# Wide softmax attention: the products of two pairs of heads in one group behind every second pair's jobs

## The chip, the cores and the metric

The kernel runs on one core of one Trainium2 chip. The metric is the device time of one execution in microseconds (us); the time of the kernel before is the median of three runs. Stretches of the trace are given in us from the span's start.

## The reference, cut to what matters

Eight layers run one after the other on x (16 batches of 112 rows, 256 wide) with a context of 375 rows per batch. The layer changed here is the wide cross-attention (L2_xattn, 16 heads of 64):

```python
q = (xn @ w_q).reshape(B, SQ, NUM_HEADS, DIM_HEAD)
kv = context @ w_kv
k, v = jnp.split(kv, 2, axis=-1)
...
scores = jnp.einsum('bqhd,bkhd->bhqk', q * SCALE, k)
attn = jax.nn.softmax(scores, axis=-1)
out = jnp.einsum('bhqk,bkhd->bqhd', attn, v).reshape(B, SQ, INNER)
out = out @ w_out + b_out
return out * jnp.tanh(gate[0])
```

The result is added to x. A narrow softmax attention (L3_xattn, 16 heads of 16, with a mask) comes later; the same function of the kernel makes both, with the switch `wide`.

## The kernel before, in words

`softmax_attention` walks over 16 batches. A batch `b` has 16 heads, taken in pairs, `pair` = 0, 2, ... 14 ("pair 6" is heads 6 and 7). Each engine has its own program, and semaphores tie them together. The first and the last two batches are written out; the others run in a hardware loop of two batches per turn.

TensorE's order in one pair (`body` in the tensor block, L1269) is:

- **S**, `scores` (L1217): two score matmuls of 375 columns, one per head, each into its own bank (`s_ps`, two banks in all). S of a pair waits until the exponentials of the pair before are done (`exp_done`, L1225), since they read the same two banks.
- **T**, `turn_p` (L1235): the probabilities of two heads four heads back (`LT = 4`) are transposed, six instructions.
- **the jobs** of this pair's two slots (`slots`, L804): projections for the next batch (K0 to K7, Q0, Q1, V0 to V5), the transposes of x for the batch after that (X), and the output projection of the batch before (Y). In the wide form slots 0 to 15 hold K0, K1, K2, K3, K4, K5 with K6, K7, nothing, Q0, Q1, Y, V0, V1 with V2, V3, V4 with V5, X. So pair 6 has the one job K7, pair 2 has K2 and K3, and pair 14 has V4, V5 and X.
- **P**, `products` (L1246): probabilities times V for two heads six heads back (`LP = 6`), 6 matmuls, each head into its own 64 columns of the array.

Every fp32 matmul is two records in the trace, so S shows x4, P of two heads x12, a K job x4.

ScalarE's order in one pair (`body`, L1041) is: exponential of the even head, evacuation of the jobs of the even slot (`job`, L990), exponential of the odd head, evacuation of the jobs of the odd slot. Behind pair 6 it takes the second half of the previous batch's output out of PSUM, behind pair 14 the first half of its own (`take_o`, L1027). VectorE takes the row minima of the scores (`lowest`, L1088), reciprocals, and copies transposed probabilities out of PSUM (`take_pt`, L1108); in pair 10 it also does the residual sum. GpSimd multiplies the probabilities by the reciprocals. The rings of probabilities and transposed probabilities are eight heads deep (`RP = 8`).

Of the kernel before, what the change touches and what calls it, by code (L numbers as in the profile page):

```python
# [21 lines left out]
H = 16  # L22
# [16 lines left out]
class Chain:  # L39
# [5 lines left out]
    def step(self, instruction):  # L45
        self.n += 1
        instruction.then_inc(self.sem, 1)
        return instruction
# [732 lines left out]
def softmax_attention(core, pre, wide):  # L781
# [11 lines left out]
    SIDE = 128 // VC  # L793
# [14 lines left out]
        slots = [[K[0]], [], [K[1]], [], [Q[0]], [], [Z], [], [V[0]], [], [Y], [], [V[1]], [], [X], []]  # L808
    order = [j for jobs in slots for j in jobs]
    LT = 4 if wide else 2  # L810
    LP = 6
    RP = 8
    J = len(order)
    assert J % 2 == 0
# [8 lines left out]
    with ExitStack() as ctx:  # L823
# [52 lines left out]
        def exists(b):  # L876
            return not isinstance(b, int) or 0 <= b < NB
# [17 lines left out]
        def behind(b, head, lag):  # L895

            return (b, head - lag) if head >= lag else (b - 1, H + head - lag)
# [8 lines left out]
        def slot_jobs(run, b, h, head, kinds):  # L906
            for kind, i in slots[head]:
                of = b + OF[kind]
                if kind in kinds and exists(of):
                    run(kind, i, b, of, (h + OF[kind]) % 2)  # L910

        with nc.Block() as block:
# [66 lines left out]
            def _(act):  # L979
# [47 lines left out]
                def take_o(b, w):  # L1027

                    act.wait_ge(pv_out, b * H + (8 * w + 8 if wide else H))
                    after(act, out["y"] if wide else done["z"], b)  # L1030
                    act.activation((onT if wide else o_sb)[:, 4 * w:4 * w + 4, :], o_ps[:, w if wide else 0, 0:4 * S].rearrange(
                        "p (c s) -> p c s", c=4), ACT.Copy).then_inc(done["o"], 1)

                def exponential(b, h, head):
                    act.wait_ge(low_done, b * H + head + 1)
                    after(act, t_out, b * H + head - RP + 1)
                    src = s_ps[head % 2][0:S, 0, 0:SK] if wide else ssb[:, head % 4, :]
                    act.activation(p_sb[:, head % RP, :], src, ACT.Exp, bias=least[:, h, head:head + 1],  # L1038
                                   scale=-1.0, accum_out=sums[:, h, head:head + 1]).then_inc(exp_done, 1)

                def body(b, h):  # L1041
                    for head in range(0, H, 2):
                        exponential(b, h, head)
                        slot_jobs(job, b, h, head, "kqvx")
                        exponential(b, h, head + 1)
                        slot_jobs(job, b, h, head + 1, "kqvx")
                        if head == (LP if wide else 2) and exists(b - 1):
                            take_o(b - 1, NO - 1)
                        if wide and head == 8 + LP:
                            take_o(b, 0)  # L1050
                projections(job)
                each_batch(act, body)
                take_o(NB - 1, NO - 1)

# [119 lines left out]
            def _(pe):  # L1174
# [42 lines left out]
                def scores(b, h, pair):  # L1217
                    if pair == 0:
                        pe.wait_ge(done["k"], made("k", b, NK - 1))
                        if wide:  # L1220
                            pe.wait_ge(done["q"], made("q", b, NQ - 1))
                        else:
                            pe.wait_ge(q_ready, b + 1)

                    after(pe, exp_done if wide else low_done, b * H + pair)  # L1225
                    for n in (pair, pair + 1):
                        r = half(n)
                        if wide:
                            q, k = qt[r, h, n // 2, :], kt_sb[r, h, n // 2, :]
                        else:  # L1230
                            q, k = qbd[r, h, n // HG, n % HG // 2, :], kt_sb[r, h, n // HG, :]
                        m = pe.matmul(s_ps[n % 2][0:S, 0, 0:SK], q, k, start=True, stop=True)  # L1232
                    m.then_inc(s_out, 2)

                def turn_p(b, h, head):  # L1235
                    if not wide:
                        pe.wait_ge(exp_done, b * H + head + 1)
                    elif head % 2 == 0:
                        pe.wait_ge(norm_done, b * H // 2 + head // 2 + 1)
                    after(pe, pt_done, b * H + head - 1)  # L1240
                    for kt in range(KT):
                        m = pe.transpose(pt_ps[head % 2][0:KP, 0, kt * S:(kt + 1) * S],  # L1242
                                         p_sb[:, head % RP, kt * KP:(kt + 1) * KP], ident[0:S, 0:S])
                    m.then_inc(t_out, 1)

                def products(b, h, head):  # L1246

                    pe.wait_ge(pt_done, b * H + head + SIDE)
                    if head == 0:
                        pe.wait_ge(done["v"], made("v", b, NV - 1))  # L1250
                    if wide and head % 8 == 0:
                        after(pe, done["o"], 2 * b - 1 + head // 8)
                    if not wide and head == 0:
                        after(pe, done["o"], b)
                    chunk = head // SIDE
                    for kt in range(KT):
                        for n in range(SIDE):
                            m = pe.matmul(o_ps[n * VC:(n + 1) * VC, chunk // 4, chunk % 4 * S:(chunk % 4 + 1) * S],  # L1258
                                          v_sb[:, h, kt, head_at(head + n), :], pt_sb[:, (head + n) % RP, kt, :],
                                          start=(kt == 0), stop=(kt == KT - 1))  # L1260
                    m.then_inc(pv_out, SIDE)

                def trail(b, h, head, lag, step):

                    at, t = behind(b, head, lag)
                    if exists(at):
                        step(at, h if head >= lag else 1 - h, t)

                def body(b, h):  # L1269
                    for pair in range(0, H, 2):  # L1270
                        scores(b, h, pair)
                        trail(b, h, pair, LT, turn_p)
                        trail(b, h, pair + 1, LT, turn_p)
                        slot_jobs(job, b, h, pair, "kqvxyz")
                        slot_jobs(job, b, h, pair + 1, "kqvxyz")
                        if (pair - LP) % SIDE == 0:
                            trail(b, h, pair, LP, products)
                pe.wait_ge(w_in, NLOADS * 16)
                if not wide:
                    for c in range(OC):  # L1280
# [4 lines left out]
                pe.wait_ge(xn_done, 1)  # L1285
                projections(job)
                each_batch(pe, body)
                for head in range(LT):
                    turn_p(NB - 1, 1, H + head - LT)
                for head in range(10 if wide else 12, H, SIDE):  # L1290
                    products(NB - 1, 1, head)
                if not wide:
                    job("z", 0, NB, NB - 1, 1)
# [944 lines left out]
def program(nc, ins, out):  # L2238
# [15 lines left out]
    3: shared_experts,  # L2254
    7: ternary_ffn,
    4: lambda core: softmax_attention(core, "L2_xattn", True),
    6: lambda core: softmax_attention(core, "L3_xattn", False),
}

# [101 lines left out]
```

## Time and profile before

| | |
|---|---|
| median of 3 runs | 3405.26 us (3404.11 to 3409.8) |
| the profiled execution's own time | 3406.88 us |
| its span | 3404.9 us |
| wide softmax attention, first S to last output projection | about 1426 to 2177 us |
| one batch of it, in the steady part | 47.62 us |
| mean granted TensorE clock over the span | 0.878 of full speed |

The profile shows one execution. The share of busy time of an engine is a mean over eight layers; what the change is worth is read from the wide attention alone, where TensorE is busy in nearly every slice. The idle time written in brackets behind a row of the timeline is counted from the modelled end of the instruction before, and a start-to-start difference between two rows is the firmer number.

### The profile page before, as it was taken

What the parts mean: (1) busy time and instruction counts of PE and PEld (TensorE: products, weight loads), DVE (VectorE), ACT (ScalarE), POOL (GpSimd) and SP (SyncE); (2) the same over time, 40 slices, a digit from 0 to 9 for tenths busy, and PEclk for the clock granted to TensorE, in tenths of its full rate; (3) what the DMA queues carried; (4) which work ended last, traced back from release to release, by engine and by line L of the source; (5) the groups of instructions that cost most, each with busy time, mean ns of one, the idle gap of its engine ahead of it and who ended that gap; (6) DMA issues with size and microseconds to landing.
All of it is one profiled execution on the core that took longest, in us unless ns stands there. A gap on an engine that the chain in (4) does not pass through costs nothing. (4 is left out here: it accounts for less than half of the span.)

```text
span 3404.9 us, 48975 instructions
## 1 busy us (share of the span) xinstructions
PE 2571.2 (76%) x15414; PEld 1780.1 (52%) x15414; DVE 1525.1 (45%) x5311; ACT 1089.5 (32%) x2415; POOL 621.5 (18%) x739
## 2 busy tenths in 40 slices
PE   3775249999478699699999999619996199997232
PEld 3664237777334355356665666418885066665121
DVE  5887612222334443333333333411111666766877
ACT  3443001111079501244444444202221055554121
POOL 0000030000322000144444444330002211111000
PEclk8888569999789889899999999759998599999555
DMA  2111033221121100100000000135553100000000
GB/s 70 45 45 53 29 136 102 78 74 51 50 71 63 51 0 0 65 10 10 5 9 9 9 9 0 66 103 178 184 173 110 53 28 20 24 21 26 0 0 22
DMA packets 62522, 174.60 MB, mean 51 GB/s; under 512 B 13531, under 2 KB 32760, under 8 KB 52952
## 3 DMA queue, kind: packets, MB, share of 16 engines
q1 hardware_dynamic: 52344, 148.58, 13.2%
q0 software_dynamic: 10080, 24.79, 2.3%
q8 instruction: 52, 0.85, 0.1%
q14 instruction: 46, 0.38, 0.0%
HBM read 143.98 MB, written 29.36 MB: 51 GB/s over the span
## 5 line engine op out<-in xcount | busy, mean ns | idle before, releaser
L2131 PE MATMUL L_ffne_up<-L_ffne_xT,L_ffne_wu 128*128 128x280 f32 (+1 forms) x1696 | 406.6, 399 | 23.8 <-DVE L_ffne_xT L2057 15.5
L2131 PEld LDWEIGHTS L_ffne_up<-L_ffne_xT,L_ffne_wu 128*128 128x128 f32 x1696 | 325.6, 193 | 95.2 <-ACT L_ffne_hT L2044 17.5
L1094 DVE TENSOR_REDUCE L_xattn_least<-L_xattn_s 112x1 f32<-112x375 f32 x256 | 128.4, 543 | 440.3 <-PE L_xattn_s L1232 440.3
L948 POOL TENSOR_SCALAR L_xattn_p<-L_xattn_p,L_xattn_rec 112x375 f32<-112x375 f32 x256 | 313.2, 1231 | 0.0
L2117 PE MATMUL L_ffne_dn<-L_ffne_wd,L_ffne_hT 128*128 128x256 f32 (+1 forms) x1312 | 288.1, 379 | 1.6 <-issue 1.6
L1242 PEld LDWEIGHTS L_xattn_pt<-ident,L_xattn_p 112*125 112x125 f32 x1536 | 191.4, 189 | 152.5 <-issue 108.7
L2117 PEld LDWEIGHTS L_ffne_dn<-L_ffne_wd,L_ffne_hT 128*128 128x128 f32 (+1 forms) x1312 | 241.1, 184 | 44.3 <-issue 2.4
L1242 PE MATMUL L_xattn_pt<-ident,L_xattn_p 112*125 112x112 f32 x1536 | 243.3, 291 | 7.6 <-POOL L_xattn_p L948 7.4
L1111 DVE COPY L_xattn_pt<-L_xattn_pt 125x336 f32<-125x336 f32 x512 | 232.7, 495 | 6.4 <-PE L_xattn_pt L1242 6.2
L1183 PE MATMUL L_xattn_job<-L_xattn_ctxT,L_xattn_wk 128*128 128x375 f32 x640 | 221.7, 486 | 1.8 <-ACT L_xattn_xt L1021 0.9
L1194 PE MATMUL L_xattn_job<-L_xattn_wv,L_xattn_ctxT 128*125 128x512 f32 (+1 forms) x576 | 220.1, 523 | 2.1 <-ACT L_xattn_v L1014 0.7
L1038 ACT ACTIVATE L_xattn_p<-L_xattn_s,L_xattn_least 112x375 f32<-112x375 f32 x256 | 145.7, 570 | 188.4 <-DVE L_xattn_least L1094 188.4
L1038 ACT ACTIVATE L_xattn_p<-L_xattn_ssb,L_xattn_least 112x375 f32<-112x375 f32 x256 | 154.4, 603 | 141.3 <-DVE L_xattn_least L1100 134.4
L2020 POOL DMA_DIRECT2D L_ffn_ybuf<-L_ffne_y x82 | 43.8, 535 | 720.0 <-DVE L_ffne_y L2069 405.6
L1100 DVE CUSTOM_DVE_ANT_0 L_xattn_ssb<-L_xattn_s,L_xattn_hide 112x375 f32<-112x375 f32 x256 | 130.8, 544 | 90.4 <-issue 90.4
L2042 ACT ACTIVATE L_ffne_sg<-L_ffne_up 128x280 f32<-128x280 f32 x128 | 51.6, 403 | 349.2 <-PE L_ffne_up L2131 349.2
L2044 ACT ACTIVATE L_ffne_hT<-L_ffne_up,L_ffne_b 128x256 f32<-128x256 f32 x168 | 79.2, 473 | 233.6 <-PE L_ffne_up L2131 231.2
L1258 PE MATMUL L_xattn_o<-L_xattn_pt,L_xattn_v 125*64 125x112 f32 (+1 forms) x3072 | 152.9, 267 | 0.6 <-DVE L_xattn_pt L1111 0.6
L946 POOL TENSOR_TENSOR pool_tick<-ident 1x1 f32<-1x1 f32 x128 | 23.4, 183 | 700.3 <-DVE L_xattn_rec L1106 700.3
L1258 PEld LDWEIGHTS L_xattn_o<-L_xattn_pt,L_xattn_v 125*64 125x64 f32 (+1 forms) x3072 | 110.3, 124 | 76.1 <-issue 56.9
L2087 DVE TENSOR_TENSOR L_ffne_hT<-L_ffne_sg,L_ffne_up 128x280 f32<-128x280 f32 x128 | 57.1, 446 | 205.2 <-ACT L_ffne_sg L2042 205.2
L1183 PEld LDWEIGHTS L_xattn_job<-L_xattn_ctxT,L_xattn_wk 128*128 128x128 f32 x640 | 115.9, 193 | 62.9 <-issue 2.5
(326 smaller groups left out, 4122.7 us busy)
## 6 DMA issues: line engine op xcount, KB each, us to landing
L_ffne_wd<-in_L_ffn_down SPq DMA_DIRECT2D x29, 1024.0 KB, 4.8
L_ffne_wu<-in_L_ffn_up SPq DMA_DIRECT2D x21, 1024.0 KB, 5.5
L_ffne_wu<-in_L_ffn_up SPq DMA_DIRECT2D x8, 2048.0 KB, 7.7
L_xattn_ctxT<-in_ctxT SPq DMA_DIRECT2D x32, 375.0 KB, 3.1
fa_ctxT<-in_ctxT SPq DMA_DIRECT2D x16, 375.0 KB, 6.3
fa_rows<-in_ctx_rows SPq DMA_DIRECT2D x16, 375.0 KB
ta_kT<-in_ctxT SPq DMA_DIRECT2D x16, 375.0 KB
ta_ctxr<-in_ctx_rows SPq DMA_DIRECT2D x16, 375.0 KB
```

Of the source, the lines that this page charges most:

```text
L948: p = pool.tensor_scalar(p_sb[:, head % RP, :], p_sb[:, head % RP, :], rec[:, h, head:head + 1], None, ALU.mult)
L1038: act.activation(p_sb[:, head % RP, :], src, ACT.Exp, bias=least[:, h, head:head + 1], scale=-1.0, accum_out=sums[:, h, head:head + 1]).th ...
L1094: dve.tensor_reduce(low, s, AX.X, ALU.min).then_inc(low_done, 1)
L1100: dve.tensor_tensor_reduce(out=ssb[:, head % 4, :], in0=s, in1=hide[:, h, :], scale=1.0, scalar=3e38, op0=ALU.add, op1=ALU.min, accum_out= ...
L1111: dve.tensor_copy(pt_sb[:, head % RP, :, :], pt_ps[head % 2][0:KP, 0, 0:KT * S].rearrange("p (k s) -> p k s", k=KT)).then_inc(pt_done, 1)
L1183: m = pe.matmul(ps[:, 0, 0:SK], wk[:, c, i * 128:(i + 1) * 128], ctxT[:, h, c, :], start=(c == 0), stop=(c == DC - 1))
L1194: m = pe.matmul(ps[0:KP, 0, n * VW:(n + 1) * VW], ctxT[:, h, c, kt * KP:(kt + 1) * KP], wv[:, c, w * VW:(w + 1) * VW], start=(c == 0), sto ...
L1242: m = pe.transpose(pt_ps[head % 2][0:KP, 0, kt * S:(kt + 1) * S], p_sb[:, head % RP, kt * KP:(kt + 1) * KP], ident[0:S, 0:S])
L1258: m = pe.matmul(o_ps[n * VC:(n + 1) * VC, chunk // 4, chunk % 4 * S:(chunk % 4 + 1) * S], v_sb[:, h, kt, head_at(head + n), :], pt_sb[:, ( ...
L2044: act.activation(hT[:, h, f, q * RH:(q + 1) * RH], src, ACT.Gelu, bias=b1[:, h, f:f + 1]).then_inc(h_done, 1)
L2117: m = pe.matmul(dn_ps[i][0:TR, 0, 0:D], hT[:, h, f, t * TR:(t + 1) * TR], wd[:, h, f, :], start=(f == 0), stop=(f == FC - 1))
L2131: m = pe.matmul(up_ps[s % RING][k][:, 0, 0:RH], wu[:, h, c, k * FF + f * 128:k * FF + (f + 1) * 128], xT[:, h, c, q * RH:(q + 1) * RH], st ...
```

## The change

In the wide form P is no longer issued for two heads in every pair, but for four heads in every second pair: at pairs 0, 4, 8 and 12, for the heads 8 to 5 back (`LP` is 8 there). Pairs 2, 6, 10 and 14 have no P. ScalarE's conditions, which used `LP`, get the numbers that they had, and the tail of the last batch has four P left instead of three. The narrow form has `SIDE = 4` and `LP = 6` as before, and its order is unchanged.

```diff
-    LP = 6
+    LP = 8 if wide else 6
...
-                        if head == (LP if wide else 2) and exists(b - 1):
+                        if head == (6 if wide else 2) and exists(b - 1):
                             take_o(b - 1, NO - 1)
-                        if wide and head == 8 + LP:
+                        if wide and head == 14:
                             take_o(b, 0)
...
-                        if (pair - LP) % SIDE == 0:
-                            trail(b, h, pair, LP, products)
+                        if (pair - LP) % 4 == 0:
+                            for head in range(pair, pair + 4, SIDE):
+                                trail(b, h, head, LP, products)
...
-                for head in range(10 if wide else 12, H, SIDE):
+                for head in range(8 if wide else 12, H, SIDE):
                     products(NB - 1, 1, head)
```

TensorE's order before, second batch, from the jobs of pair 4 to P of pair 8 (L1183 is a K job, L1258 is P, L1232 is S, L1242 is T, L1189 is a Q job; the counts are matmuls, half of the trace's records):

```order
L1183 MATMUL L_xattn_job<-L_xattn_ctxT,L_xattn_wk 128x375 x6
L1258 MATMUL L_xattn_o<-L_xattn_pt,L_xattn_v 64x112 x6
L1232 MATMUL L_xattn_s<-L_xattn_kt,L_xattn_qt 112x375 x2
L1242 MATMUL L_xattn_pt<-ident,L_xattn_p 125x112 x6
L1183 MATMUL L_xattn_job<-L_xattn_ctxT,L_xattn_wk 128x375 x2
L1258 MATMUL L_xattn_o<-L_xattn_pt,L_xattn_v 64x112 x6
L1232 MATMUL L_xattn_s<-L_xattn_kt,L_xattn_qt 112x375 x2
L1242 MATMUL L_xattn_pt<-ident,L_xattn_p 125x112 x6
L1189 MATMUL L_xattn_job<-L_xattn_xt,L_xattn_wq 128x112 x16
L1258 MATMUL L_xattn_o<-L_xattn_pt,L_xattn_v 64x112 x6
```

The same place now:

```order
L1183 MATMUL L_xattn_job<-L_xattn_ctxT,L_xattn_wk 128x375 x6
L1258 MATMUL L_xattn_o<-L_xattn_pt,L_xattn_v 64x112 x12
L1232 MATMUL L_xattn_s<-L_xattn_kt,L_xattn_qt 112x375 x2
L1242 MATMUL L_xattn_pt<-ident,L_xattn_p 125x112 x6
L1183 MATMUL L_xattn_job<-L_xattn_ctxT,L_xattn_wk 128x375 x2
L1232 MATMUL L_xattn_s<-L_xattn_kt,L_xattn_qt 112x375 x2
L1242 MATMUL L_xattn_pt<-ident,L_xattn_p 125x112 x6
L1189 MATMUL L_xattn_job<-L_xattn_xt,L_xattn_wq 128x112 x16
L1258 MATMUL L_xattn_o<-L_xattn_pt,L_xattn_v 64x112 x12
```

Behind the job of pair 6 (the K job x2) S of pair 8 now follows directly; P stands twice as long behind pairs 4 and 8.

The other end of the pattern, from pair 14 to pair 0 of the next batch (L1194 is a V job, L1200 is X), as one piece of the difference:

```order
 L1194 MATMUL L_xattn_job<-L_xattn_wv,L_xattn_ctxT 125x512 x4
 L1200 MATMUL L_xattn_job<-ident,L_xattn_xn 128x112 x2
-L1258 MATMUL L_xattn_o<-L_xattn_pt,L_xattn_v 64x112 x6
 L1232 MATMUL L_xattn_s<-L_xattn_kt,L_xattn_qt 112x375 x2
 L1242 MATMUL L_xattn_pt<-ident,L_xattn_p 125x112 x6
 L1183 MATMUL L_xattn_job<-L_xattn_ctxT,L_xattn_wk 128x375 x4
-L1258 MATMUL L_xattn_o<-L_xattn_pt,L_xattn_v 64x112 x6
+L1258 MATMUL L_xattn_o<-L_xattn_pt,L_xattn_v 64x112 x12
```

P of pair 14 went behind the jobs of pair 0, and X is followed by S. ScalarE, VectorE, GpSimd and the DMA queues issue what they issued before, in the same order.

## Rows read from the trace of the kernel before

**Rows 1.** The page's 40 slices: TensorE busy tenths, and its granted clock in tenths.
```profile
PE   3775249999478699699999999619996199997232
...
PEclk8888569999789889899999999759998599999555
```

**Rows 2.** One steady batch: window, us, busy PE, PEld, DVE, ACT, POOL, PEclk, DMA.
```profile
1631.21:1678.83 47.62, 46.90 (x283) 28.86 (x283) 17.75 (x48) 19.82 (x53) 20.92 (x25) 1.00 0.03 8
```

**Rows 3.** TensorE's groups by line, 13 steady batches; idle us before, and releaser.
```profile
L1232 PE MATMUL L_xattn_s<-L_xattn_kt,L_xattn_qt 64*112 64x375 f32 x416 | 92.4, 521 | 9.5 <-ACT L_xattn_p L1038 9.5
```

**Rows 4.** TensorE's timeline from pair 14 to pair 8: start us, us, instructions.
```profile
1705.17 0.80 PE L1258 MATMUL L_xattn_o<-L_xattn_pt,L_xattn_v 125*64 125x112 f32 x12
1706.29 0.89 PE L1232 MATMUL L_xattn_s<-L_xattn_kt,L_xattn_qt 64*112 64x375 f32 x4 [0.32 <-ACT L_xattn_p L1038]
...
1715.41 0.80 PE L1258 MATMUL L_xattn_o<-L_xattn_pt,L_xattn_v 125*64 125x112 f32 x12
1716.13 0.89 PE L1232 MATMUL L_xattn_s<-L_xattn_kt,L_xattn_qt 64*112 64x375 f32 x4
...
1722.32 0.89 PE L1232 MATMUL L_xattn_s<-L_xattn_kt,L_xattn_qt 64*112 64x375 f32 x4
...
1723.88 1.44 PE L1183 MATMUL L_xattn_job<-L_xattn_ctxT,L_xattn_wk 128*128 128x375 f32 x4
1725.25 0.80 PE L1258 MATMUL L_xattn_o<-L_xattn_pt,L_xattn_v 125*64 125x112 f32 x12
1726.45 0.89 PE L1232 MATMUL L_xattn_s<-L_xattn_kt,L_xattn_qt 64*112 64x375 f32 x4 [0.40 <-ACT L_xattn_p L1038]
```

**Rows 5.** ScalarE's timeline, same stretch: exponentials (L1038) of heads 15, 3, 7; K7 (L997).
```profile
1705.58 0.57 ACT L1038 ACTIVATE L_xattn_p<-L_xattn_s,L_xattn_least 112x375 f32<-112x375 f32 x1
...
1714.63 0.57 ACT L1038 ACTIVATE L_xattn_p<-L_xattn_s,L_xattn_least 112x375 f32<-112x375 f32 x1
...
1725.36 0.48 ACT L997 ACTIVATE L_xattn_kt<-L_xattn_job 128x375 f32<-128x375 f32 x1 [0.78 <-PE L_xattn_job L1183]
1725.74 0.57 ACT L1038 ACTIVATE L_xattn_p<-L_xattn_s,L_xattn_least 112x375 f32<-112x375 f32 x1
```

**Rows 6.** TensorE's timeline in the narrow attention: a K job before S, and before P.
```profile
2851.70 1.44 PE L1183 MATMUL L_xattn_job<-L_xattn_ctxT,L_xattn_wk 128*128 128x375 f32 x4
2853.07 0.89 PE L1232 MATMUL L_xattn_s<-L_xattn_kt,L_xattn_qbd 64*112 64x375 f32 x4
...
2854.80 1.44 PE L1183 MATMUL L_xattn_job<-L_xattn_ctxT,L_xattn_wk 128*128 128x375 f32 x4
2856.17 0.78 PE L1258 MATMUL L_xattn_o<-L_xattn_pt,L_xattn_v 125*32 125x112 f32 x24
```

**Rows 7.** The P of pair 0, its 5th and its 11th instruction, by two timelines of 0.01 us.
```profile
1710.73 0.36 PE L1258 MATMUL L_xattn_o<-L_xattn_pt,L_xattn_v 125*64 125x112 f32 x4
...
1711.02 0.27 PE L1258 MATMUL L_xattn_o<-L_xattn_pt,L_xattn_v 125*64 125x112 f32 x2
```

**Rows 8.** VectorE's timeline at the end of pair 10: residual's last step, minima of pair 12.
```profile
1739.71 0.17 DVE L104 TENSOR_SCALAR mv<-mv 112x2 f32 x1 [0.16 <-DVE mv L103]
1740.89 1.00 DVE L1094 TENSOR_REDUCE L_xattn_least<-L_xattn_s 112x1 f32<-112x375 f32 x2 [1.00 <-PE L_xattn_s L1232]
```

**Rows 9.** TensorE's timeline in the last batch: T, T in the tail, the last products.
```profile
2146.10 0.91 PE L1242 MATMUL L_xattn_pt<-ident,L_xattn_p 112*125 112x112 f32 x6 [1.07 <-POOL L_xattn_p L948]
...
2165.33 1.60 PE L1242 MATMUL L_xattn_pt<-ident,L_xattn_p 112*125 112x112 f32 x6 [1.16 <-POOL L_xattn_p L948]
...
2169.43 3.26 PE L1258 MATMUL L_xattn_o<-L_xattn_pt,L_xattn_v 125*64 125x112 f32 x36
```

**Rows 10.** Busy us of PE, PEld, DVE, ACT, POOL, then PEclk, in three stretches of the last batch.
```profile
2145.00:2155.00 10.00, 7.53 (x61) 5.46 (x60) 5.88 (x15) 4.09 (x13) 8.69 (x10) 1.00 0.01 2
...
2160.00:2165.00 5.00, 2.52 (x22) 1.58 (x22) 2.69 (x8) 2.18 (x7) 4.81 (x6) 1.00 0.00 0
2165.00:2172.60 7.60, 6.30 (x48) 5.71 (x48) 2.03 (x4) 0.00 (x0) 2.84 (x4) 0.55 0.00 0
```

## The prediction

> **What bounds the kernel now.** I read the slices of the page first. The layer that the change touches is the stretch from about 1426 to 2177 us, where TensorE shows nines in every slice and the clock is full [rows 1]. Then one batch alone: in 47.62 us TensorE is busy 46.90 us, while VectorE, ScalarE and GpSimd stand at 18 to 21 us [rows 2]. So TensorE's own stream sets the time here, and every us that the stream becomes longer or shorter in a batch counts some 15 times. What TensorE waits for in the steady part is one thing: in 13 batches S is held 9.5 us by an exponential and by nothing else of size [rows 3]. The timeline shows where: once at pair 8 and once at pair 0 of each batch, 26 times in all, with 0.40 and 0.32 us in brackets [rows 4].
>
> By starts the waits are a bit longer. Where nothing is waited for, S starts 0.72 us after P (1715.41 to 1716.13). Behind pair 6 it starts 1.20 us after P (1725.25 to 1726.45) and behind pair 14 1.12 us after (1705.17 to 1706.29). The waits are 0.48 and 0.40 us [rows 4]. ScalarE's rows tell why. Its order in pair 6 is exponential 6, evacuation of K7, exponential 7; K7 is the only job of that pair, so its evacuation begins at 1725.36, when TensorE is already in P, and exponential 7 begins at 1725.74. S of pair 8 starts 0.71 us after that exponential's start. In pair 14 the evacuation of V5 stands before exponential 15, which begins at 1705.58, and S follows 0.71 us later again [rows 5, 4]. So behind these two pairs S is set by a chain that starts at the end of a job: job, evacuation, exponential, S. P runs in the shadow of that chain.
>
> **The change part by part.** The arithmetic is the same; 12 records of P leave pairs 2, 6, 10 and 14 and stand behind those of pairs 4, 8, 12 and 0.
>
> What a pair gains that loses its P. A K job of four records followed directly by S takes 1.37 us from start to start (2851.70 to 2853.07), and followed by P it takes 1.37 us too (2854.80 to 2856.17) [rows 6]. In the wide form K7 before P takes the same 1.37 us (1723.88 to 1725.25) [rows 4]. So S can stand where P stood, and what falls away is P's start to S's start, 0.72 us, provided S is not held.
>
> What a pair pays that gets a second P. Between the 5th and the 11th record of a P lie 0.29 us (1710.73 to 1711.02), six records, so the stream costs 0.048 us per record and 12 more cost 0.58 us [rows 7]. The rest of the 0.72 us, 0.14 us, is entry and exit of the group, paid once. A second P is nowhere traced behind a first in the steady part; the bounds are 0.58 us, if it streams on, and 0.72 us, if it pays entry and exit again. I take 0.58, since its wait, for heads copied two pairs earlier, has long been met, and nothing else stands between the two.
>
> That entry and exit cost is a drain between shapes of the array. The Trainium skill, TensorEngine Tiling (Array Packing), Key Properties, says that changing the tiling mode, not merely the tile, drains TensorE; S uses 64 rows, P uses 64 columns, the jobs the whole array. The trace agrees with the 0.14 us above. By that rule alone each merged group is a gain, and that is the second rival below.
>
> Now each pair that loses its P:
>
> - Pair 2: exponential 3 begins at 1714.63, so S of pair 4 is allowed 0.71 us later, at 1715.34. TensorE is ready for it at 1715.41, P's old place [rows 5, 4]. The gain is the full 0.72 us, with 0.07 us to spare.
> - Pair 10: Y is not ScalarE's and V0 stands behind exponential 11, so no exponential is held. VectorE's residual ends at 1739.88, and the minima of pair 12 would begin at 1740.89 − 0.72 = 1740.17, still behind it [rows 8]. The gain is 0.72 us.
> - Pair 6: exponential 7 does not move relative to K7, so S of pair 8 stays 2.57 us behind K7's start (1723.88 to 1726.45) whether P stands there or not [rows 4, 5]. The gain is nothing; the wait grows from 0.48 to 1.20 us.
> - Pair 14: the same behind V5. The gain is nothing; the wait grows from 0.40 to 1.12 us.
>
> So one batch pays 4 × 0.58 = 2.32 us and gains 2 × 0.72 = 1.44 us: 0.88 us more. Put another way, two P that stood for free in a wait have been moved to places where TensorE has nothing to wait for.
>
> Other waits keep their order. Copies of transposed probabilities need the ring slot of eight heads back, whose P now stands at least two pairs before them; both `take_o` find their last P at pairs 4 and 12, as before. I cost these at nothing, with the cover of those pairs (over 4 us each, 1722.32 to 1726.45 being a short one [rows 4]); GpSimd's 20.92 us per batch leave it the same room [rows 2].
>
> Edges. Batch 0 has no P at pairs 0 to 4; it pays at pairs 8 and 12 and gains at pair 10: 1.16 − 0.72 = 0.44 us. Batches 1 to 14 pay 14 × 0.88 = 12.3 us. The last batch has no K, Q, V or X jobs and is held by exponentials and GpSimd; there P moves inside waits. Its tail, though, issues 36 records of P at the end, at about half clock (3.26 us, clock 0.55, the lower level of 1.2 GHz), and will issue 48: 12 × 3.26/36 = 1.1 us more, or 0.6 us if the clock is back by then [rows 9, 10]. I take 1.1.
>
> The sum is 0.44 + 12.3 + 1.1 = 13.8 us. On the profiled execution, 3406.88 us (span 3404.9 and about 2 us around it), that makes 3420.7 us; on the median of the three runs, 1.6 us lower, 3405.26 + 13.8 = 3419.0 us, which is 0.4% slower. A difference of 0.2%, 6.8 us, is about what a measurement of this kernel can tell from none.
>
> **The rivals.** First, *the saved drains decide* (faster). If the chain behind pairs 6 and 14 gave way, so that S followed the job there as it does in pair 2, a batch would pay 2.32 and gain 4 × 0.72 = 2.88 us, 0.56 us less: 15 × 0.56 = 8.4 us, and 3397 us or a little above. This is what the rule of the skill named above gives by itself. Against it: S needs exponential 7, and that instruction stands behind K7's evacuation in ScalarE's own order, which is not changed [rows 5]. The point that decides is what pairs 6 and 14 give back each: with 0.44 us each the batch is even, with 0.72 us it is the full gain.
>
> Second, *a part of the wait gives way*: each of the two pairs gives back between 0.2 and 0.7 us, and the whole lies within 0.2% of before, 3399 to 3412 us. Nothing in the rows names a part of that chain that would shorten; ScalarE was idle 0.78 us before K7's evacuation, so it is not behind with its work [rows 5].
>
> Third, *the clock falls in the longer waits* (much slower). TensorE now stands idle about 1.2 us twice in 48 us. Where the clock fell to its lower level, in the tail, TensorE had been busy 2.52 of the 5 us before; in the last batch it was busy 7.53 of 10 us, with waits of 1.07 us for GpSimd, and the clock stayed at 1.00 [rows 10, 9]. Pair 6 will be busy about 3 of 4.1 us, like the latter. In the tail a record of P took 3.26/36 = 0.091 us against 0.048, so work takes about twice as long [rows 9, 7]. If the clock fell at each wait and some 3 us of work behind it were doubled, 29 places would add about 87 us to the forecast: 3506 us. The Trainium skill, TensorE: Matmul & The Clock Gate, part 1, says that the throttled clock is the default and activity releases it; the last batch's rows show that waits of this size did not bring it down here.
>
> Fourth, *the second P pays entry and exit again*: 4 × 0.72 − 1.44 = 1.44 us per batch, 14.5 × 1.44 + 1.1 = 22 us, 3427 us. A wait or a register step between the two groups would do it. Against it: the records inside a P follow each other without regard to the head they belong to.
>
> **How the numbers follow.** The forecast, two P moved out of the shadow, gets 0.82; the saved drains 0.05; part of the wait 0.07; the clock 0.03; the second group at full price 0.03. The likeliest gives 3419.0. The range goes down to 3412, where the second rival begins, and up to 3426, almost the fourth; the terms themselves (0.58 to 0.65 us for the second group, 0.6 to 1.1 us for the tail, and a median of three that moves by an us or two) need 3416 to 3424. Faster by over 0.2% is 0.05, within 0.2% is 0.07, slower by over 0.2% is 0.88.
>
> **What the changed profile would show.** Right: a steady batch of 48.5 us; the bracket before S of pairs 8 and 0 grown to about 1.1 us, and S in total held about 28 us in 13 batches; K3 followed by S after the same time as by P; P x24 with 1.30 us from its start to S's start; 48 records of P in the tail. Wrong: a batch under 47.62 us with S of pair 8 nearer than 2.57 us to K7's start (first rival); a clock under 1.00 in the slices from 1450 to 2130 us (third); P x24 taking 1.45 us (fourth); a new wait, most likely of S of pair 4 for exponential 3, where the margin is 0.07 us.

## The result

The changed kernel takes 3424.09 us (median of 6 runs, 3421.66 to 3427.57) against 3407.53 us (3404.11 to 3412.57) for the kernel before, run beside it: ratio 1.0048, 95% interval 1.0035 to 1.006. It is slower by 12 to 20 us; the profiled span went from 3404.9 to 3421.8 us.

One steady batch of the wide attention (the same columns as [rows 2]; the window goes from one S of pair 0 to the next):

```profile
1663.14:1711.61 48.47, 46.29 (x282) 28.82 (x283) 17.78 (x48) 19.84 (x53) 20.95 (x24) 1.00 0.03 8
```

It is 48.47 us long, where [rows 2] has 47.62. TensorE does the same work and is busy less of the time by the profile's count, 46.29 us against 46.90: it did save entries and exits of P. The batch is longer all the same, so TensorE must wait more. The groups by line over 13 steady batches say for what (TensorE, idle before, and releaser):

```profile
L1232 PE MATMUL L_xattn_s<-L_xattn_kt,L_xattn_qt 64*112 64x375 f32 x416 | 92.3, 521 | 28.4 <-ACT L_xattn_p L1038 28.4
```

In [rows 3] S was held 9.5 us by the exponentials, here 28.4 us. The timeline of TensorE, from X of pair 14 to S of pair 8, shows the places:

```profile
1710.20 0.36 PE L1200 MATMUL L_xattn_job<-ident,L_xattn_xn 112*128 112x112 f32 x2
1711.61 0.89 PE L1232 MATMUL L_xattn_s<-L_xattn_kt,L_xattn_qt 64*112 64x375 f32 x4 [1.05 <-ACT L_xattn_p L1038]
...
1715.81 1.37 PE L1258 MATMUL L_xattn_o<-L_xattn_pt,L_xattn_v 125*64 125x112 f32 x24
1717.11 0.89 PE L1232 MATMUL L_xattn_s<-L_xattn_kt,L_xattn_qt 64*112 64x375 f32 x4
...
1718.67 2.71 PE L1183 MATMUL L_xattn_job<-L_xattn_ctxT,L_xattn_wk 128*128 128x375 f32 x8
1721.30 0.89 PE L1232 MATMUL L_xattn_s<-L_xattn_kt,L_xattn_qt 64*112 64x375 f32 x4
...
1729.62 1.44 PE L1183 MATMUL L_xattn_job<-L_xattn_ctxT,L_xattn_wk 128*128 128x375 f32 x4
1732.19 0.89 PE L1232 MATMUL L_xattn_s<-L_xattn_kt,L_xattn_qt 64*112 64x375 f32 x4 [1.13 <-ACT L_xattn_p L1038]
```

S of pair 8 starts 2.57 us after K7 (1729.62 to 1732.19), to the hundredth what it was with P between them [rows 4]. The bracket grew from 0.40 to 1.13 us, and that before S of pair 0 from 0.32 to 1.05. P of four heads takes 1.30 us to the next S (1715.81 to 1717.11) where two heads took 0.72. S of pair 4 stands where P stood, 2.63 us behind the start of its K jobs, and waits for nothing. In the kernel before, P stood there, 2.64 us behind them (to 1715.41 [rows 4]); its S of pair 2 and the K jobs behind it:

```profile
1711.21 0.89 PE L1232 MATMUL L_xattn_s<-L_xattn_kt,L_xattn_qt 64*112 64x375 f32 x4
...
1712.77 2.71 PE L1183 MATMUL L_xattn_job<-L_xattn_ctxT,L_xattn_wk 128*128 128x375 f32 x8
```

ScalarE's rows of pair 6 keep their order and distances (evacuation of K7, exponential 7):

```profile
1731.10 0.48 ACT L997 ACTIVATE L_xattn_kt<-L_xattn_job 128x375 f32<-128x375 f32 x1 [0.78 <-PE L_xattn_job L1183]
1731.48 0.57 ACT L1038 ACTIVATE L_xattn_p<-L_xattn_s,L_xattn_least 112x375 f32<-112x375 f32 x1
```

S follows 0.71 us behind the exponential's start, as in [rows 5].

### The profile page after: what moved, and what is told of

Its sections match the earlier page's. It is cut to its first block and busy times, and to the rows that moved or that the text cites. A ratio compares the mean times of both kernels' runs of the same rounds, so it can differ in the third digit from the quotient of the medians.

```text
span 3421.8 us, 48981 instructions
## 1 busy us (share of the span) xinstructions
PE 2566.3 (75%) x15414; PEld 1781.7 (52%) x15414; DVE 1527.1 (45%) x5311; ACT 1090.6 (32%) x2415; POOL 623.1 (18%) x739
## 5 line engine op out<-in xcount | busy, mean ns | idle before, releaser
L1242 PEld LDWEIGHTS L_xattn_pt<-ident,L_xattn_p 112*125 112x125 f32 x1536 | 191.2, 188 | 153.0 <-issue 106.5
L1242 PE MATMUL L_xattn_pt<-ident,L_xattn_p 112*125 112x112 f32 x1536 | 243.1, 291 | 8.2 <-POOL L_xattn_p L948 8.0
L1183 PE MATMUL L_xattn_job<-L_xattn_ctxT,L_xattn_wk 128*128 128x375 f32 x640 | 222.8, 487 | 1.8 <-ACT L_xattn_xt L1021 0.9
L1194 PE MATMUL L_xattn_job<-L_xattn_wv,L_xattn_ctxT 128*125 128x512 f32 (+1 forms) x576 | 220.1, 523 | 2.1 <-ACT L_xattn_v L1014 0.7
L1038 ACT ACTIVATE L_xattn_p<-L_xattn_s,L_xattn_least 112x375 f32<-112x375 f32 x256 | 145.9, 571 | 200.9 <-DVE L_xattn_least L1094 200.9
L1038 ACT ACTIVATE L_xattn_p<-L_xattn_ssb,L_xattn_least 112x375 f32<-112x375 f32 x256 | 154.5, 604 | 141.2 <-DVE L_xattn_least L1100 134.3
L1183 PEld LDWEIGHTS L_xattn_job<-L_xattn_ctxT,L_xattn_wk 128*128 128x128 f32 x640 | 116.3, 193 | 63.6 <-issue 3.3
L1194 PEld LDWEIGHTS L_xattn_job<-L_xattn_wv,L_xattn_ctxT 128*125 128x125 f32 x576 | 103.2, 188 | 77.9 <-issue 70.5
L1232 PE MATMUL L_xattn_s<-L_xattn_kt,L_xattn_qt 64*112 64x375 f32 x512 | 113.6, 520 | 35.1 <-ACT L_xattn_p L1038 35.0
```

What stands on the lines that cost most here:

```text
L1183: m = pe.matmul(ps[:, 0, 0:SK], wk[:, c, i * 128:(i + 1) * 128], ctxT[:, h, c, :], start=(c == 0), stop=(c == DC - 1))
L1194: m = pe.matmul(ps[0:KP, 0, n * VW:(n + 1) * VW], ctxT[:, h, c, kt * KP:(kt + 1) * KP], wv[:, c, w * VW:(w + 1) * VW], start=(c == 0), sto ...
```

## The experiments

The theory: P of pairs 6 and 14 stood for free in a wait that a chain job, evacuation, exponential sets; the change moved them where nothing is waited for. The rivals: groups of four cost more by themselves; or the saved entries and exits decide. "Before" is the kernel before, run on the same chip beside each group of runs (3405.55 and 3405.54 us). The ratio of the change itself is to the 3407.53 us of its own group. The batch is the distance of two S of pair 0 in the steady part of the timeline.

| run | batch us | median us | ratio to before, interval |
|---|---|---|---|
| before | 47.62 | | |
| the change | 48.47 | 3424.09 | 1.0048 (1.0035 to 1.006) |
| e2_two_ten | 47.32 | 3401.64 | 0.999 (0.9981 to 0.9999) |
| e3_six_fourteen | 48.77 | 3425.41 | 1.0062 (1.0046 to 1.0077) |
| e1_shift | 46.15 | 3386.38 | 0.9945 (0.9932 to 0.9959) |
| e4_evac_late | 47.22 | 3399.33 | 0.9981 (0.9972 to 0.999) |
| e5_before_late | 47.10 | 3398.43 | 0.9978 (0.9969 to 0.9987) |
| e6_late_invert | 46.15 | 3376.25 | 0.9916 (0.9902 to 0.993) |
| e8_before_late_invert | 46.75 | 3386.08 | 0.9948 (0.9934 to 0.9962) |
| e7_shift_invert | 46.15 | 3376.42 | 0.9918 (0.9904 to 0.9932) |

**The change in two halves.** Against the changed kernel, with `moved` = (2, 10) in the one and (6, 14) in the other:

```diff
-                        if (pair - LP) % 4 == 0:
-                            for head in range(pair, pair + 4, SIDE):
-                                trail(b, h, head, LP, products)
+                        if wide:
+                            if pair not in moved:
+                                if (pair - 2) % H in moved:
+                                    trail(b, h, pair, 8, products)
+                                trail(b, h, pair, 6, products)
...
```

The narrow form keeps its own condition. With `moved` = (2, 10) the tail of the last batch has three P left, as before the change; with (6, 14) it has four.

> The other half of the change: only P of pairs 2 and 10 moves, behind the P of pairs 4 and 12. Shadow theory: nothing is taken out of a wait, each merged group gains 0.15 us: 47.62 - 0.31 = 47.3 us a batch, some 4.5 us less than before, ratio 0.9987. If every merged group costs the same as in the whole change, 48.0 us, ratio 1.002.

> Half of the change: only P of pairs 6 and 14 moves, behind the P of pairs 8 and 0; pairs 2, 4, 10 and 12 keep one P each. Shadow theory: 47.62 + 2 x 0.58 = 48.8 us a batch, slower than the whole change, some 16.5 us over before, ratio 1.005. If every merged group costs the same (0.85/4 us each), 48.0 us, ratio 1.002. If the saved drains decided, 47.3 us.

The first half takes 47.32 us a batch, 0.30 less than before; the second 48.77, 1.15 more. Their sum, 0.85, is the whole change. So a merged group is not a loss by itself: with its pair outside a wait it gains 0.15 us, and the whole loss comes from pairs 6 and 14. Both batches came out as the theory had it, and no rival's numbers fit both. The median of the second rose by 20 us, 3.4 more than expected: in its profile the last batch took 42.00 us to its output projection, where it takes 38.37 in the kernel before.

**The same groups, two pairs later.**

```diff
-                        if (pair - LP) % 4 == 0:
+                        if (pair - LP) % 4 == (2 if wide else 0):
...
-                for head in range(8 if wide else 12, H, SIDE):
+                for head in range(10 if wide else 12, H, SIDE):
```

> The same groups of four heads as in the change, but behind the jobs of pairs 2, 6, 10 and 14. If the change lost because it took P out of the shadow of the exponential behind pairs 6 and 14, the groups of 1.30 us now stand in that shadow (1.20 and 1.12 us), both waits are gone, and a steady batch takes 47.62 - 8 x 0.72 - 0.88 + 4 x 1.30 = 46.2 us: about 21 us less than before, ratio 0.994. If groups of four heads cost more by themselves, wherever they stand, a batch stays near 48.5 us, ratio 1.005. If only the saved drains count and the waits stay, 47.0 us, ratio 0.997.

The timeline of TensorE in that run, at the places where the change made it wait:

```profile
1695.38 1.37 PE L1258 MATMUL L_xattn_o<-L_xattn_pt,L_xattn_v 125*64 125x112 f32 x24
1696.68 0.89 PE L1232 MATMUL L_xattn_s<-L_xattn_kt,L_xattn_qt 64*112 64x375 f32 x4
...
1713.39 1.44 PE L1183 MATMUL L_xattn_job<-L_xattn_ctxT,L_xattn_wk 128*128 128x375 f32 x4
1714.77 1.37 PE L1258 MATMUL L_xattn_o<-L_xattn_pt,L_xattn_v 125*64 125x112 f32 x24
1716.07 0.89 PE L1232 MATMUL L_xattn_s<-L_xattn_kt,L_xattn_qt 64*112 64x375 f32 x4
```

No bracket is left: K7 to S is now 2.68 us, 0.11 over the chain's 2.57, and P fills it. A batch takes 46.15 us. The same grouping that lost 0.85 us a batch in one place gains 1.47 in the other. The median fell by 19 us instead of 21: in the profile the last batch took 44.24 us to its output projection instead of 38.37.

**The chain taken away.** Slots 6 and 14 are emptied into 7 and 15, so ScalarE takes exponentials 7 and 15 first; TensorE's order does not change.

```diff
-[K[4]], [K[5], K[6]], [K[7]], [], [Q[0]], [Q[1]], [Y],
-                 [V[0]], [V[1], V[2]], [V[3]], [V[4], V[5]], [X]]
+[K[4]], [K[5], K[6]], [], [K[7]], [Q[0]], [Q[1]], [Y],
+                 [V[0]], [V[1], V[2]], [V[3]], [], [V[4], V[5], X]]
```

With merged groups, and with one P per pair as before:

> The changed kernel, with K7 moved from the even slot of pair 6 to the odd one, and V4 and V5 from the even slot of pair 14 to the odd one, before X: TensorE's order is the same, and ScalarE takes exponentials 7 and 15 before these evacuations instead of behind them. If the chain job, evacuation, exponential holds S there, S now follows the job directly: 48.47 - 1.20 - 1.12 = 46.2 us a batch, about 21 us less than before, ratio 0.994. If the time was lost in TensorE's own stream, a batch stays at 48.5 us, ratio 1.005.

> The kernel before with the same two slots moved, one P per pair. The chain theory: the waits of 0.48 and 0.40 us go, 47.62 - 0.88 = 46.74 us a batch, about 12.5 us less, ratio 0.996. Then merged groups without waits must be worth 4 x 0.14 = 0.58 us a batch, the distance to the changed kernel with the same slots. If the waits in brackets are no lost time, 47.62 us, ratio 1.000.

Both fell short: 47.22 and 47.10 us instead of 46.2 and 46.74. The timeline of the first, pair 6 and after:

```profile
1720.24 1.44 PE L1183 MATMUL L_xattn_job<-L_xattn_ctxT,L_xattn_wk 128*128 128x375 f32 x4
1721.61 0.89 PE L1232 MATMUL L_xattn_s<-L_xattn_kt,L_xattn_qt 64*112 64x375 f32 x4
1723.50 0.90 PE L1242 MATMUL L_xattn_pt<-ident,L_xattn_p 112*125 112x112 f32 x6 [1.00 <-POOL L_xattn_p L948]
```

S does follow K7 after 1.37 us, so the chain held it and nothing else did. But T of pair 8 now comes too early. In the changed kernel it had come 0.25 us after the end of the GpSimd rows that it needs:

```profile
1730.32 2.44 POOL L948 TENSOR_SCALAR L_xattn_p<-L_xattn_p,L_xattn_rec 112x375 f32<-112x375 f32 x2
...
1733.01 0.91 PE L1242 MATMUL L_xattn_pt<-ident,L_xattn_p 112*125 112x112 f32 x6
```

The list of TensorE's waits of this run between 1488 and 2100 us (who, for whom: us in total, times, longest) has this one row:

```profile
PE L_xattn_pt L1242 <- POOL L_xattn_p L948: 12.1, 12, 1.0
```

The list of the second run, to 2090 us, has:

```profile
PE L_xattn_pt L1242 <- POOL L_xattn_p L948: 3.4, 12, 0.3
```

Most of what the chain gave back at pair 6 went into a wait that lay right behind it: pair 8 grew by 1.07 of the 1.20 us in the first run, by 0.35 of the 0.48 in the second. The gain at pair 14 stayed.

**And the wait behind it.** The reciprocals that GpSimd waits for stood behind the next pair's row minima in VectorE's order:

```diff
-                        at, t = behind(b, pair, 2)
-                        if wide and exists(at):
-                            invert(at, h if pair >= 2 else 1 - h, t, 2)
...
+                        if wide:
+                            invert(b, h, pair, 2)
...
-                if wide:
-                    invert(NB - 1, 1, H - 2, 2)
```

> The run with the late evacuations and merged groups, with one more edit: VectorE takes the reciprocals of a pair's sums at the end of the same pair, no longer behind the next pair's minima, so GpSimd can start a pair earlier. In the run without it S followed K7 at once (pair 6 fell from 4.13 to 2.93 us), and T of pair 8 then waited 1.0 us for GpSimd, 12.1 us in 12 times. If that wait is what gave the gain back, a batch now takes 46.15 us instead of 47.23, some 15 us less than that run and ratio 0.994 to before. If GpSimd's wait is set by something else (its own 2.6 us for a pair, or the bank of T), it stays at 47.2 us.

> The kernel before, one P per pair, with the late evacuations and the early reciprocals: 47.62 - 0.48 - 0.40 = 46.74 us a batch if both waits now vanish, ratio about 0.996. Its distance to the merged groups with the same two edits is then the worth of merging where nothing waits: 4 x 0.15 = 0.6 us a batch. If merging were a loss by itself, this one is the faster of the two.

46.15 and 46.75 us: both as expected, and TensorE has no wait in the steady batches of either run. The merged run's timeline (its lines are three lower):

```profile
1710.67 1.44 PE L1180 MATMUL L_xattn_job<-L_xattn_ctxT,L_xattn_wk 128*128 128x375 f32 x4
1712.04 0.89 PE L1229 MATMUL L_xattn_s<-L_xattn_kt,L_xattn_qt 64*112 64x375 f32 x4
1712.86 0.91 PE L1239 MATMUL L_xattn_pt<-ident,L_xattn_p 112*125 112x112 f32 x6
```

T follows S after 0.82 us. With nothing waited for, merging is worth 46.75 − 46.15 = 0.60 us a batch, four times 0.15: the saved entries and exits count in full as soon as no wait swallows them. The medians moved further than expected (ratios 0.9916 and 0.9948 against 0.994 and 0.996, about 9 and 6 us). By the profiles the first and the last batch account for 5.8 us of it in the merged run and 6.6 in the other; what is left of the merged run's 9 us is not shown to come from this layer.

**The best two.** The shifted groups with the early reciprocals:

> The groups behind pairs 2, 6, 10 and 14 (46.15 us a batch) with the early reciprocals. No engine waits for GpSimd in the steady part there, so a batch stays at 46.15 us. In the last batch T waits 1.07 us for GpSimd in pairs 2, 6, 10 and 14; without these waits the last batch and its tail (44.2 us from its first S to its output projection) become some 6 to 10 us shorter: ratio about 0.992 to before. If the last batch is held by the exponentials alone, no change against the run without the edit, ratio 0.9945.

The steady batch stays at 46.15 us, and the last batch and its tail fall from 44.2 to 32.7 us (first S at 2107.95, output projection at 2140.60). Part of the 11.6 us is the clock, below; the profile of the run without the reciprocals is the slowest of its five executions. This run and the one with late evacuations, 3376.4 and 3376.3 us, are the fastest, about 29 us under before, and can't be told apart.

## Why the prediction was right, step by step

**P of pairs 6 and 14 gives back nothing.** Right: 2.57 us from K7 to S in both kernels, and the two half changes put 1.15 us of loss there and 0.30 of gain on pairs 2 and 10. The shifted groups and the moved evacuations show the cause from two sides.

**A second P costs 0.58 us.** Measured 1.30 − 0.72 = 0.58; it streams on without a second entry, so the fourth rival is out.

**Pairs 2 and 10 gain 0.72 us.** Right in the steady batches, where pair 2 went from 4.92 us (1711.21 to 1716.13) to 4.19 (1717.11 to 1721.30); the margin of 0.07 us for exponential 3 held.

**The sum.** From S of pair 0 in batch 1 to that in batch 15 the changed kernel took 678.76 us against 666.86, 11.9 us more, where 12.3 was forecast. Batch 0 cost 0.99 us (42.60 against 41.61) instead of 0.44: its short pair 10 brought T of pair 12 before GpSimd's products.

```profile
1454.09 0.89 PE L1232 MATMUL L_xattn_s<-L_xattn_kt,L_xattn_qt 64*112 64x375 f32 x4
1455.46 0.91 PE L1242 MATMUL L_xattn_pt<-ident,L_xattn_p 112*125 112x112 f32 x6 [0.48 <-POOL L_xattn_p L948]
```

The step that failed there is "gains at pair 10" for batch 0, and "I cost these at nothing" for GpSimd; it is the kind of wait that the moved evacuations later met in every batch, there at pair 8. The last batch to its output projection cost 39.25 − 38.37 = 0.88 us instead of 1.1; of it the 48 records at the end are 3.92 − 3.26 = 0.66:

```profile
2182.62 3.92 PE L1258 MATMUL L_xattn_o<-L_xattn_pt,L_xattn_v 125*64 125x112 f32 x48
```

Together 13.8 us, as forecast. That it agrees to a tenth is luck: the three terms were off by −0.4, +0.55 and −0.2 us, and these cancel. The tail's own term was over-sized: its 12 more records took 0.66 us, near the 0.6 that the prediction had given for a clock that is back, and not 1.1.

The medians moved 16.6 us and the spans 16.9; the sum lies in the interval of 12 to 20. Of the 5.1 us between the forecast median (3419.0) and the measured one, 2.3 are the base: the median of the kernel before was 3405.26 in its three runs and 3407.53 in six. The rest is an excess of about 3 us. In the profiled pair it lies outside the changed layer, most of it in the narrow attention, which took 433.2 us before and 435.5 after, from its first instruction on GpSimd to the end of its last output projection. From its first S to its last the two are equal to 0.1 us (401.40 and 401.44); the difference is its start, where the granted clock was 0.86 before and 0.71 after from the first matmul to the first S; its first K jobs, before and then after:

```profile
2716.71 2.79 PE L1183 MATMUL L_xattn_job<-L_xattn_ctxT,L_xattn_wk 128*128 128x375 f32 x8 [0.57 <-ACT L_xattn_xt L1024]
...
2732.06 4.27 PE L1183 MATMUL L_xattn_job<-L_xattn_ctxT,L_xattn_wk 128*128 128x375 f32 x8 [0.57 <-ACT L_xattn_xt L1024]
```

In the other runs, which don't touch the narrow attention either, these jobs took 2.79 or 5.37 us and the whole 433.4 to 436.8, so 435.5 lies within what executions of that part vary by. Whether the medians' excess has the same cause is not shown.

**The rivals.** The rule of the saved drains came out as a gain of 0.15 us per merged group: real, but the 0.30 us of pairs 2 and 10 are a quarter of the 1.15 that the two uncovered P cost. No part of the wait gave way. The clock stayed at 1.00 in the steady batch, with 1.2 us of idle time twice in each.

## What to carry to other kernels

Work in the shadow of a wait was free here, so before moving or merging it, ask what ends the wait: if a chain on another engine does, the time stays and the moved work is added where it lands. Merging small groups was worth its saved entries (0.15 us each) only where the engine then waited for nothing; where there is a wait anyway, put the merged group into it. And when a wait is taken away, look at the next consumer: here GpSimd's result had been on time by less than 0.3 us, and became the new wait at once.

## What the runs showed of the hardware that was not expected

The clock of TensorE fell in the last batch of the shifted run. Two stretches of that batch (window, us, busy PE, PEld, DVE, ACT, POOL, PEclk, DMA):

```profile
2111.97:2116.70 4.73, 2.61 (x14) 1.28 (x14) 2.90 (x8) 1.94 (x6) 2.60 (x3) 0.93 0.02 5
2116.70:2125.00 8.30, 7.53 (x44) 5.25 (x44) 2.96 (x8) 2.00 (x8) 4.13 (x6) 0.63 0.00 0
```

The first stretch is S, T, S, with waits of 1.05 and 1.07 us in front of the second S and of the next T; TensorE was busy 2.61 us of 4.73. Then the granted clock went to the lower level (1.2 GHz) for a while, and T took 1.60 us instead of 0.91. But these waits do not decide it. The same S, T, S with waits of 1.06 and 1.07 us and 2.61 us busy stands in the last batch of the changed kernel, and again later in the shifted run, at full clock, and T behind it took 0.91 us:

```profile
2157.87:2162.62 4.75, 2.61 (x16) 1.28 (x15) 2.92 (x8) 2.09 (x6) 3.21 (x4) 1.00 0.00 0
...
2129.87:2134.61 4.74, 2.61 (x16) 1.27 (x14) 2.91 (x8) 1.65 (x5) 2.60 (x3) 1.00 0.00 2
```

What makes the difference is open. The profiled execution of the shifted run was the slowest of its five (3393.99 us, median 3386.38), so the fall need not be in each of them. With the early reciprocals T no longer waits for GpSimd inside the last batch, while S still waits 1.06 us four times. In that run's profile the clock stayed up to the end, where the last 36 records of P took 1.95 us instead of the 3.26 of the kernel before [rows 9] (line 1255 is P there):

```profile
2137.92 1.95 PE L1255 MATMUL L_xattn_o<-L_xattn_pt,L_xattn_v 125*64 125x112 f32 x36
```

So in the last batch a saved wait came with a saved fall of the clock; how much of the 11.6 us each of the two is worth, one execution of each run does not show.
